# Two recurrent layers in halves: the other half's groups of work placed between the scan steps by a weight per group in place of their count

## The chip, the cores and the metric

One core of a Trainium2 chip. The metric is the device time of one execution in microseconds (us), the median of several runs. TensorE (PE) multiplies matrices, VectorE (DVE) works element by element and scans, ScalarE (ACT) applies functions, GpSimd (POOL) helps with element work, SyncE (SP) issues the transfers. Every engine takes its own instructions strictly in the order in which they are written, and waits on semaphores for the others.

## The reference, cut to what matters

Four layers run one after the other on x (4 sequences of 256 tokens, 256 channels): a cross-attention with a small MLP, two recurrent layers of the RWKV kind, and a cross-attention layer with an MLP. The change touches the order of work in the two recurrent layers alone. One of them, in short:

```python
xa = _ln(x, ln1_w, ln1_b)
sx = previous token's xa - xa
xxx = tanh((xa + sx * maa_x) @ maa_w1)          # 5 x 32 numbers per token
xk, xw, xv, xr, xg = (xa + sx * (maa_stack[j] + xxx[j] @ maa_w2[j]) for j in range(5))
w = exp(-exp(time_decay + tanh(xw @ td_w1) @ td_w2))
r, k, v, g = xr @ Wr.T, xk @ Wk.T, xv @ Wv.T, silu(xg @ Wg.T)
def step(s, rkvw):                               # over the 256 tokens; heads of 8 channels
    a = k_t[..., :, None] * v_t[..., None, :]
    out = einsum('bhi,bhij->bhj', r_t, u * a + s)
    return a + w_t[..., :, None] * s, out
og = groupnorm(out) * gn_w + gn_b
x1 = x + og * g @ Wo.T
xc = _ln(x1, ln2_w, ln2_b)                       # then a token shift as above
x = x1 + sigmoid(xr2 @ Wfr.T) * (square(relu(xk2 @ Wfk.T)) @ Wfv.T)
```

## The kernel before

Channels lie on the 128 partitions (two channel tiles), tokens along the free dimension. The batch is cut into two halves of two sequences each (512 tokens), and the halves run out of phase: while one half goes through its scan, the other half does the dense work that lies before and behind its own.

**The scan** of a half is 16 steps: two channel tiles by eight value lanes. The scan over the 256 tokens is one VectorE instruction, so a step is short:

- a "spread" on TensorE (L936, two matmuls: the high and the low part of v) copies one lane of v to all partitions of its head. Two PSUM banks are used in turn, so the spread of step n+1 may run while step n is worked on; it waits only until VectorE has read the bank of step n-1
- on VectorE a tiny start-state instruction (L1360), the product with k from PSUM (L1362) and the scan (L1370)
- on GpSimd the product with r (L2113)
- a "reduce" on TensorE (L948, one fp32 product that the trace records as two matmuls), which adds the lane into the output bank; ahead of the first reduce of each channel tile stands one more product of the same shape (L946).

In the order of the program a step has two places, an even one (2n) and an odd one (2n+1). At place 2n VectorE gets the start state and the product of step n, and TensorE the spread of step n+1 and the reduce of step n-2. At place 2n+1 VectorE gets the scan and GpSimd its product. Place 0 also issues the first two spreads; place 32, the last, issues reduces 14 and 15. `rwkv_step` in each engine's block writes this.

**The groups** of the other half are named pieces of work; each engine's `rwkv_part` writes its share of a group. Ahead of the scan: `we`, `n1a` to `n1c` (layer norm: statistics on VectorE L1408 to L1413, the root on ScalarE L1784, L1417 and L1420 on VectorE, eight transposes on TensorE L868, two ScalarE evictions L1790), `shift1` (VectorE L1379, L1383), `z` (TensorE L878, tanh on ScalarE L1795), `lora0` to `lora4` (TensorE L891), `mix0` to `mix4` (VectorE L1433, L1438), `prod0` to `prod4` (TensorE L901, with ScalarE evictions), `bon1` (VectorE L1442), `bon2` (TensorE L924) and `bon3` (VectorE L1448, L1451, which makes the bonus term and the low part of v that the half's own scan starts from). Behind the scan: `g0` (ScalarE reads the scan's output L1825, L1826), `g1` (TensorE L1018, then ln and exp on ScalarE L1830, L1833), `g2` (VectorE L1456, L1460), `wo` (TensorE L1031), `x1` (VectorE L1465, L1484), a second layer norm `n2a` to `n2c` with the same lines, `shift0` (VectorE L1379, L1383), `fk` (TensorE L1038), `fr` (L1049, sigmoid on ScalarE L1857), `fv` (L1059) and `x2` (VectorE L1472, L1474, L1484). For the first half, eight small groups `pk0` to `pk3` and `pv0` to `pv3` prepare the last layer's bias terms (TensorE L824 to L852, ScalarE).

**The four phases.** The scan of a half runs beside these groups: phase 1 (layer 1, half 0: beside it 16 places of groups ahead of half 1's scan), phase 2 (layer 1, half 1: the groups behind half 0's scan, then half 0's groups ahead of the scan of layer 2), phase 3 (layer 2, half 0: the same for half 1, without `pk` and `pv`) and phase 4 (layer 2, half 1: the groups behind half 0's last scan). What stands behind half 1's last scan runs alone at the end, beside the first projections of the last layer.

**What sets the order** is written out by hand in `places()` (L107 to L122): for each phase it takes the list of groups and the 32 places, and puts group number k at a place in proportion to k; the groups of a place stand behind the step's own instructions on every engine. `PLACES` is then read by the loop of each engine's `rwkv()` (TensorE L1062, VectorE L1486, ScalarE L1859, GpSimd L2117).

Of the kernel before, what the change touches and what calls it, by code (L numbers as in the profile page):

```python
# [90 lines left out]
STEPS = CT * S8  # L91
# [3 lines left out]
def before_steps(r, h):  # L95
    names = ["we n1a", "n1b", "n1c", "shift1", "z lora0", "mix0", "lora1 prod0", "mix1", "lora2 prod1", "mix2", "lora3 prod2",
             "mix3", "lora4 prod3", "mix4 bon1", "prod4 bon2", "bon3"]
    return [[(n, r, h) for n in x.split()] for x in names]


def after_steps(r, h):
    names = ["g0", "g1"] + ([f"pk{k}" for k in range(PK_PARTS)] if h == 0 else []) + ["g2", "wo", "x1", "n2a", "n2b", "n2c"]
    names += ([f"pv{k}" for k in range(PK_PARTS)] if h == 0 else []) + ["shift0", "fk", "fr", "fv", "x2"]
    return [[(n, r, h) for n in x.split()] for x in names]


def places():  # L107
    out = [(None, x) for x in before_steps(0, 0)]
    phases = [((0, 0), before_steps(0, 1)), ((0, 1), after_steps(0, 0) + before_steps(1, 0)),
              ((1, 0), after_steps(0, 1) + before_steps(1, 1)), ((1, 1), after_steps(1, 0))]  # L110
    for (r, h), groups in phases:
        for k in range(2 * STEPS):
            lo, hi = (len(groups) * x // (2 * STEPS) for x in (k, k + 1))
            out.append(((r, h, k), [y for x in groups[lo:hi] for y in x]))
        out.append(((r, h, 2 * STEPS), []))


    between = {"g2": ["cx", "cw"], "wo": ["kp0", "kp1"], "n2b": ["kh0", "kh1", "kl0", "kl1"], "n2c": ["kp2", "kp3"],
               "shift0": ["kh2", "kl2", "kh3", "kl3"]}
    for x in after_steps(1, 1):  # L120
        out += [(None, x)] + [(None, [(n, 1, 1)]) for n in between.get(x[-1][0], ())]
    return out  # L122


PLACES = places()


# [2191 lines left out]
```

## Time and profile before

| | us |
|---|---|
| median of 3 runs (1969.43 to 1971.28) | 1970.26 |
| the profiled execution's own time | 1970.21 |
| its span | 1968.4 |
| PE busy in the span | 1791.2 (91%) |
| DVE busy | 1418.1 (72%) |
| ACT busy | 952.0 (48%) |
| POOL busy | 549.7 (28%) |

The four phases lie between 437.9 and 766.4 us from the start of the span, a sixth of it; a timeline by engine and the busy times of stretches are the views to read them by. Idle time stands in square brackets behind an instruction, with the engine and line that ended it.

### The profile page before, as it was taken

To read this page: it belongs to the slowest core of one execution; us is meant where nothing else is said; L and a number is where in the kernel's file an instruction comes from. 1 tells how busy PE (TensorE), PEld (TensorE's weight loads), DVE (VectorE), ACT (ScalarE), POOL (GpSimd) and SP (SyncE) were. 2 spreads that over 40 slices of the span, in tenths; PEclk is the share of its full clock that TensorE was granted. 3 is DMA by queue.
4 is the path that set the end of the run, shared out by engine and by line. 5 is a ranking of instruction groups with operands and counts; after the bars stand their busy time and mean duration, and the time that the engine had idled before them with its cause. 6 is when DMAs were issued, how large, how long until landed. Compare 5 with 4: busy or idle time off the path is not lost.

```text
span 1968.4 us, 31038 instructions
## 1 busy us (share of the span) xinstructions
PE 1791.2 (91%) x10160; PEld 1374.7 (70%) x10160; DVE 1418.1 (72%) x3152; ACT 952.0 (48%) x2055; POOL 549.7 (28%) x976
## 2 busy tenths in 40 slices
PE   6988998989887886799999999998999999999969
PEld 4555555634443443589888988896898889888858
DVE  6666772159967686578788887876787878887864
ACT  2544563131333233455555555554555555555542
POOL 3000001003311135043434343431434343434240
PEclk9999999989999998899999999998999999999989
DMA  3000002020200011000000000000000000000000
GB/s 141 6 11 17 1 2 107 14 93 0 86 0 0 0 44 62 14 15 18 21 15 21 8 21 13 21 9 14 9 23 15 21 9 21 19 16 8 24 22 22
DMA packets 18507, 48.42 MB, mean 25 GB/s; under 512 B 2292, under 2 KB 8823, under 8 KB 16631
## 3 DMA queue, kind: packets, MB, share of 16 engines
q1 hardware_dynamic: 18424, 47.34, 7.3%
q8 instruction: 49, 0.80, 0.2%
q14 instruction: 34, 0.28, 0.0%
HBM read 46.22 MB, written 1.05 MB: 24 GB/s over the span
## 4 chain that ended last, share of the span: by engine, by line
PE 51%; DVE 6%; ACT 3%; issue 3%; DVEq 0%; POOL 0%; ACTq 0%
PE psum L968 43%; PE psum L1094 5%; ACT arena L1892 1%; DVE small L1537 1%; DVE a_probs_low L1567 1%; DVE x_by_token L1562 1%; PE psum L632 1%; PE psum L1038 0%; PE psum L1174 0%; DVE small L1549 0%; PE psum L1210 0%; DVE small L1547 0%; PE psum L1059 0%; DVE small L1543 0%; DVE arena L1258 0%
## 5 line engine op out<-in xcount | busy, mean ns | idle before, releaser
L2031 POOL TENSOR_TENSOR arena<-arena,small 128x32 f32<-128x32 f32 x256 | 61.2, 239 | 679.0 <-DVE small L1549 679.0
L1892 ACT ACTIVATE arena<-psum,small 128x512 f32<-128x512 f32 x256 | 175.7, 686 | 111.4 <-DVE small L1543 108.0
L1567 DVE TENSOR_TENSOR a_probs_low<-psum,a_probs_high 128x512 fp32r<-128x512 f32 x256 | 176.1, 689 | 0.5 <-ACT a_probs_high L1901 0.5
L1537 DVE TENSOR_REDUCE small<-psum 128x1 f32<-128x512 f32 x256 | 174.5, 682 | 1.7 <-PE psum L968 1.7
L2032 POOL TENSOR_SCALAR arena<-arena,small 128x480 f32<-128x480 f32 x256 | 170.8, 667 | 0.0
L968 PE MATMUL psum<-a_probs_high,a_values_high 128*128 128x256 f32 x512 | 147.4, 288 | 20.5 <-DVE a_probs_low L1567 14.4
L1762 ACT ACTIVATE a_keys_high<-psum,arena 128x512 fp32r<-128x512 f32 x128 | 88.0, 688 | 154.6 <-PE psum L968 154.6
L2113 POOL TENSOR_TENSOR arena<-arena 128x512 f32<-128x512 f32 x64 | 80.1, 1253 | 286.0 <-DVE arena L1370 217.6
L1094 PE MATMUL psum<-selections,arena 128*128 128x128 f32 x1024 | 153.0, 272 | 0.5 <-POOL arena L2032 0.5
L1901 ACT ACTIVATE a_probs_high<-psum 128x512 fp32r<-128x512 f32 x256 | 151.4, 592 | 1.5
L968 PE MATMUL psum<-a_value_weights_high,ctx_high 128*128 128x256 f32 x512 | 145.5, 284 | 0.0
L968 PE MATMUL psum<-a_probs_high,a_values_low 128*128 128x256 f32 x512 | 144.6, 282 | 0.0
L968 PE MATMUL psum<-a_probs_low,a_values_high 128*128 128x256 f32 x512 | 144.2, 282 | 0.0
L968 PE MATMUL psum<-a_value_weights_high,ctx_low 128*128 128x256 f32 x512 | 144.1, 281 | 0.0
L968 PE MATMUL psum<-a_value_weights_low,ctx_high 128*128 128x256 f32 x512 | 143.8, 281 | 0.0
L1760 ACT ACTIVATE a_values_high<-psum 128x512 fp32r<-128x512 f32 x128 | 76.5, 598 | 136.8 <-PE psum L968 136.7
L1735 ACT ACTIVATE arena<-psum 128x512 f32<-128x512 f32 x192 | 108.5, 596 | 56.9 <-PE psum L773 53.6
L1094 PEld LDWEIGHTS psum<-selections,arena 128*128 128x128 f32 x1024 | 121.2, 140 | 14.2 <-POOL arena L2032 1.0
L1393 DVE SCALAR_TENSOR_TENSOR a_keys_low<-psum,arena,a_keys_high 128x512 fp32r<-128x512 f32 x128 | 95.7, 749 | 32.3 <-ACT a_keys_high L1762 32.1
L968 PEld LDWEIGHTS psum<-a_probs_high,a_values_high 128*128 128x128 f32 x512 | 96.6, 189 | 31.0 <-issue 28.4
L968 PE MATMUL psum<-a_keys_high,a_queries_high 128*128 128x512 f32 x256 | 108.3, 423 | 5.7 <-ACT arena L1892 3.4
L1555 DVE TENSOR_TENSOR a_heads_low<-psum,a_heads_high 128x256 fp32r<-128x256 f32 x128 | 54.3, 424 | 79.4 <-ACT a_heads_high L1897 79.4
(279 smaller groups left out, 5046.8 us busy)
## 6 DMA issues: line engine op xcount, KB each, us to landing
arena<-in_wp SPq DMA_DIRECT2D x32, 257.0 KB, 2.6
arena<-in_w SPq DMA_DIRECT2D x4, 1024.0 KB, 6.1
ctx_by_channel<-in_wqt SPq DMA_DIRECT2D x2, 2048.0 KB, 11.2
ctx_by_channel<-in_wof SPq DMA_DIRECT2D x2, 2048.0 KB, 8.4
arena<-in_wv SPq DMA_DIRECT2D x16, 256.0 KB, 2.7
arena<-in_wo SPq DMA_DIRECT2D x32, 128.0 KB, 2.0
rwkv_weights<-in_rw SPq DMA_DIRECT2D x1, 3040.0 KB, 9.8
arena<-in_rw SPq DMA_DIRECT2D x1, 3040.0 KB, 9.9
```

Of the source, the lines that this page charges most:

```text
L968: ins = mm(out, x[u], y[v], start=k == 0 and j == 0, stop=k == len(lhsTs) - 1 and j == len(PARTS) - 1)
L1094: ins = pe.transpose(PS[:, T_BANKS[n % 2], k * P:(k + 1) * P], P3[:, n % 4, k * P:(k + 1) * P], IDENT)
L1393: ins = dve.scalar_tensor_tensor(dst, bank, WB[p][:, WHICH[what]:WHICH[what] + 1], high.bitcast(F32), ALU.add, ALU.subtract)
L1537: dve.tensor_reduce(small(0, n, p), PS[:, n % 2, :], AX.X, ALU.max).then_inc(a_mx, 1)
L1567: dve.tensor_tensor(PT3[n // 2 % 2][1][:, :, cols], PS[:, T_BANKS[n % 2], :].rearrange("p (k n) -> p k n", k=KT3), PT3[n // 2 % 2][0][:, : ...
L1735: A(PT0[c % 4][:, r, :], PS[:, 4 + t % 2, :], ACT.Exp, scale=1.0 / D0).then_inc(p_exp, 1)
L1760: ins = A(dst, bank.rearrange("p (k n) -> p k n", k=2), ACT.Copy)
L1762: ins = A(dst, bank, ACT.Identity, bias=WB[p][:, WHICH[what]:WHICH[what] + 1])
L1892: A(P3[:, n % 4, :], PS[:, n % 2, :], ACT.Exp, bias=small(1, n, p), scale=SCALE3, accum_out=small(2, n, p)).then_inc(a_exp, 1)
L1901: A(PT3[n // 2 % 2][0][:, :, (n % 2) * P:(n % 2 + 1) * P], PS[:, T_BANKS[n % 2], :].rearrange("p (k n) -> p k n", k=KT3), ACT.Copy).then_i ...
L2032: pool.tensor_scalar(row[:, LEAD:], row[:, LEAD:], rec, 1.0, ALU.mult, ALU.mult).then_inc(a_p, 1)
L2113: pool.tensor_tensor(by_batch(H.RS[it % 2]), H.SE[it % 2][:, :, 0:T], by_batch(H.RC[:, ct, :]), ALU.mult).then_inc(r_rs[h], 1)
```

## The change

A table WORK gives each group a weight by the first four letters of its name (1 where it has none). For each phase the weights are summed along the list, and a group's place is 32 times the share of the weight that stands ahead of it.

```diff
+WORK = {"z": 7, "lora": 3, "prod": 7, "mix0": 3, "mix1": 3, "mix2": 3, "mix3": 3, "mix4": 3, "bon1": 3, "bon3": 6,
+        "shif": 5, "g1": 4, "g2": 5, "wo": 4, "x1": 3, "x2": 4, "fk": 7, "fr": 4, "fv": 4, "n1b": 2, "n2b": 2}
...
+        sums = [sum(WORK.get(y[0][:4], 1) for x in groups[:k] for y in x) for k in range(len(groups) + 1)]
+        at = [2 * STEPS * sums[k] // sums[-1] for k in range(len(groups))]
         for k in range(2 * STEPS):
-            lo, hi = (len(groups) * x // (2 * STEPS) for x in (k, k + 1))
-            out.append(((r, h, k), [y for x in groups[lo:hi] for y in x]))
+            out.append(((r, h, k), [y for x, place in zip(groups, at) if place == k for y in x]))
```

No instruction is added or taken away; groups and steps change places. The places (before, then now) of the groups that the prediction speaks of:

| | phase 1 | phase 2 | phase 3 | phase 4 |
|---|---|---|---|---|
| g2 | | 6, 1 | 3, 1 | 10, 5 |
| wo | | 6, 3 | 4, 2 | 12, 8 |
| x1 | | 7, 3 | 5, 3 | 13, 10 |
| n2a, n2b | | 8 and 9, 4 | 6 and 7, 3 and 4 | 15 and 16, 12 and 13 |
| shift0 | | 14, 6 | 9, 4 | 25, 17 |
| fk, fr, fv | | 15, 16, 17; now 7, 9, 9 | 11, 12, 13; now 6, 7, 8 | 27, 28, 30; now 20, 24, 27 |
| x2 | | 18, 10 | 14, 9 | 31, 29 |
| n1a, n1b | 1 and 3, 0 | 19, 11 and 12 | 15 and 16, 10 | |
| shift1 | 7, 1 | 21, 12 | 18, 11 | |
| z, lora0 | 9, 3 | 22, 13 | 19, 12 | |
| mix4 | 27, 25 | 30, 27 | 29, 27 | |
| prod4, bon2 | 29, 27 | 31, 28 | 30, 28 | |
| bon3 | 31, 29 | 31, 30 | 31, 30 | |

First place: VectorE at the end of phase 2 and the start of phase 3 (line numbers of the changed kernel are 7 higher; the scan L1370 prints as a SCALAR_TENSOR_TENSOR here). Before:

```order
L1442 SCALAR_TENSOR_TENSOR arena<-arena,channel_vectors 128x512 x2
L1370 SCALAR_TENSOR_TENSOR arena<-arena 128x514
L1448 TENSOR_TENSOR arena<-psum,arena 128x512 x2
L1451 TENSOR_TENSOR r_v_low_60<-arena,r_v_high_59 128x512 x2
L1360 TENSOR_TENSOR arena<-start_states 128x2
L1362 TENSOR_TENSOR arena<-psum,arena 128x2x256
```

Now:

```order
L1449 SCALAR_TENSOR_TENSOR arena<-arena,channel_vectors 128x512 x2
L1367 TENSOR_TENSOR arena<-start_states 128x2
L1369 TENSOR_TENSOR arena<-psum,arena 128x2x256
L1377 SCALAR_TENSOR_TENSOR arena<-arena 128x514
L1367 TENSOR_TENSOR arena<-start_states 128x2
L1369 TENSOR_TENSOR arena<-psum,arena 128x2x256
L1455 TENSOR_TENSOR arena<-psum,arena 128x512 x2
L1458 TENSOR_TENSOR r_v_low_60<-arena,r_v_high_59 128x512 x2
L1377 SCALAR_TENSOR_TENSOR arena<-arena 128x514
L1367 TENSOR_TENSOR arena<-start_states 128x2
L1369 TENSOR_TENSOR arena<-psum,arena 128x2x256
```

The last scan (step 15) stood ahead of `bon3` (L1448, L1451) and now stands behind it, and a whole step more follows `bon1` (L1442).

Second place: VectorE at the start of phase 2, from the first step's scan to `g2` (L1456, L1460). Before:

```order
L1370 SCALAR_TENSOR_TENSOR arena<-arena 128x514
L1360 TENSOR_TENSOR arena<-start_states 128x2
L1362 TENSOR_TENSOR arena<-psum,arena 128x2x256
L1370 SCALAR_TENSOR_TENSOR arena<-arena 128x514
L1360 TENSOR_TENSOR arena<-start_states 128x2
L1362 TENSOR_TENSOR arena<-psum,arena 128x2x256
L1370 SCALAR_TENSOR_TENSOR arena<-arena 128x514
L1360 TENSOR_TENSOR arena<-start_states 128x2
L1362 TENSOR_TENSOR arena<-psum,arena 128x2x256
L1456 SCALAR_TENSOR_TENSOR arena<-arena,channel_vectors 128x512 x2
L1460 SCALAR_TENSOR_TENSOR arena<-arena,channel_vectors 128x512 x2
L1370 SCALAR_TENSOR_TENSOR arena<-arena 128x514
```

Now:

```order
L1377 SCALAR_TENSOR_TENSOR arena<-arena 128x514
L1463 SCALAR_TENSOR_TENSOR arena<-arena,channel_vectors 128x512 x2
L1467 SCALAR_TENSOR_TENSOR arena<-arena,channel_vectors 128x512 x2
L1367 TENSOR_TENSOR arena<-start_states 128x2
L1369 TENSOR_TENSOR arena<-psum,arena 128x2x256
L1377 SCALAR_TENSOR_TENSOR arena<-arena 128x514
```

`g2` followed the scans of steps 0 to 2 and the product of step 3; now it follows the scan of step 0.

Third place: TensorE at the start of phase 1, from the norm's transposes (L868) to `lora0` (L891). Before:

```order
L868 MATMUL psum<-selections,arena 128x128 x8
L936 MATMUL psum<-r_v_high_59,spread 128x512
L936 MATMUL psum<-r_v_low_60,spread 128x512
L948 MATMUL psum<-arena,selections 128x512
L936 MATMUL psum<-r_v_high_59,spread 128x512
L936 MATMUL psum<-r_v_low_60,spread 128x512
L948 MATMUL psum<-arena,selections 128x512
L878 MATMUL psum<-arena,rwkv_weights 128x512 x2
L878 MATMUL psum<-arena,rwkv_weights 32x512 x2
L891 MATMUL psum<-arena,rwkv_weights 128x512 x2
```

Now:

```order
L875 MATMUL psum<-selections,arena 128x128 x8
L943 MATMUL psum<-r_v_high_59,spread 128x512
L943 MATMUL psum<-r_v_low_60,spread 128x512
L885 MATMUL psum<-arena,rwkv_weights 128x512 x2
L885 MATMUL psum<-arena,rwkv_weights 32x512 x2
L898 MATMUL psum<-arena,rwkv_weights 128x512 x2
```

Spreads up to step 5 and reduces up to step 2 stood ahead of `lora0`; now spreads up to step 2 and no reduce stand there.

## Rows read from the trace of the kernel before

**Rows 1.** Four phases: length, busy PE, PEld, DVE, ACT, POOL; PEclk, DMA share, GB/s

```profile
437.90:506.50 68.60, 62.19 (x148) 27.82 (x149) 61.99 (x90) 15.40 (x24) 21.81 (x19) 0.90 0.00 0
506.50:606.80 100.30, 86.57 (x291) 42.24 (x289) 73.67 (x132) 32.38 (x52) 20.22 (x24) 0.95 0.12 42
606.80:705.70 98.90, 82.05 (x216) 40.69 (x217) 72.47 (x132) 30.89 (x47) 19.29 (x18) 0.93 0.00 0
705.70:766.40 60.70, 49.44 (x209) 27.24 (x210) 51.61 (x89) 16.34 (x28) 22.88 (x22) 0.97 0.19 70
```

**Rows 2.** Timeline of PE, heads of phases 1 and 2 (start, us, what, [idle before])

```profile
454.46 5.47 PE L878 MATMUL psum<-arena,rwkv_weights 128*128 128x512 f32 x8 [2.64 <-DVE arena L1383]
...
538.00 5.26 PE L1038 MATMUL psum<-arena,rwkv_weights 128*128 128x512 f32 x8 [2.81 <-DVE arena L1383]
```

**Rows 3.** Timeline of PE, second part of phase 2 and the seam

```profile
564.93 5.47 PE L878 MATMUL psum<-arena 128*128 128x512 f32 x8 [2.64 <-DVE arena L1383]
571.08 1.98 PE L891 MATMUL psum<-arena 128*128 128x512 f32 x4 [0.68 <-ACT arena L1795]
...
585.15 0.50 PE L936 MATMUL psum<-r_v_high,spread 128*128 128x512 f32 x1
...
585.71 1.02 PE L948 MATMUL psum<-arena,selections 128*128 128x512 f32 x2
586.57 1.88 PE L891 MATMUL psum<-arena 128*128 128x512 f32 x4
588.28 3.60 PE L901 MATMUL psum<-arena 128*128 128x512 f32 x8
...
602.87 1.88 PE L924 MATMUL psum<-arena,selections 128*128 128x512 f32 x4
604.59 1.88 PE L948 MATMUL psum<-arena,selections 128*128 128x512 f32 x4
606.78 0.47 PE L936 MATMUL psum<-r_v_high,spread 128*128 128x512 f32 x1 [0.31 <-issue]
```

**Rows 4.** Timeline of DVE, steps of phase 1

```profile
438.66 0.69 DVE L1362 TENSOR_TENSOR arena<-psum,arena 128x512 f32<-128x512 f32 x1 [0.77 <-PE psum L936]
...
447.20 1.23 DVE L1370 TENSOR_TENSOR_SCAN arena<-arena 128x514 f32<-128x514 f32 x1
...
449.17 1.71 DVE L1370 TENSOR_TENSOR_SCAN arena<-arena 128x514 f32<-128x514 f32 x1
```

**Rows 5.** Timeline of DVE, head of phase 2

```profile
514.95 2.07 DVE L1456 SCALAR_TENSOR_TENSOR arena<-arena,channel_vectors 128x512 f32<-128x512 f32 x2
...
523.28 0.14 DVE L1360 TENSOR_TENSOR arena<-start_states 128x2 f32<-128x2 f32 x1
...
555.54 0.21 DVE L1408 COPY arena<-shift_rows 128x2 f32<-128x2 f32 x2
...
557.26 0.18 DVE L1417 RECIPROCAL token_rstd<-token_std 128x4 f32<-128x4 f32 x1 [0.36 <-ACT token_std L1784]
```

**Rows 6.** Timeline of DVE, seam between phases 2 and 3, and head of phase 3

```profile
600.74 1.22 DVE L1370 TENSOR_TENSOR_SCAN arena<-arena 128x514 f32<-128x514 f32 x1
604.00 1.48 DVE L1448 TENSOR_TENSOR arena<-psum,arena 128x512 f32<-128x512 f32 x2 [2.04 <-PE psum L924]
605.40 1.28 DVE L1451 TENSOR_TENSOR r_v_low<-arena,r_v_high 128x512 fp32r<-128x512 f32 x2
...
613.41 1.42 DVE L1456 SCALAR_TENSOR_TENSOR arena<-arena,channel_vectors 128x512 f32<-128x512 f32 x2 [1.34 <-ACT arena L1833]
```

**Rows 7.** Groups by line, phases 1 to 4: GpSimd's product (busy, mean ns, idle)

```profile
L2113 POOL TENSOR_TENSOR arena<-arena 128x512 f32<-128x512 f32 x64 | 80.1, 1253 | 286.0 <-DVE arena L1370 217.6 <-PE psum L948 68.5
```

**Rows 8.** Timeline of PE, head of phase 3

```profile
662.00 3.82 PE L878 MATMUL psum<-arena 128*128 128x512 f32 x8 [1.44 <-DVE arena L1383]
```

**Rows 9.** Timeline of DVE, the last groups of phase 4

```profile
755.33 0.69 DVE L1362 TENSOR_TENSOR arena<-psum,arena 128x512 f32<-128x512 f32 x1 [1.56 <-PE psum L936]
...
762.14 0.42 DVE L1472 TENSOR_TENSOR arena<-psum,arena 128x256 f32<-128x256 f32 x1 [4.81 <-PE psum L1059]
```

## The prediction, made before the changed kernel was run

> **What bounds the kernel now.** I read the busy times by phase first, then the timelines of TensorE and VectorE side by side, then the idle times with what ended them. The four phases last 68.6, 100.3, 98.9 and 60.7 us; TensorE is busy for 62, 87, 82 and 49 of them, VectorE for 62, 74, 72 and 52 [rows 1]. No engine fills a phase; each phase has two kinds of stretch, and that is what decides here.
>
> The **head** of a phase is a chain that hops between engines: layer norm, shift, the long products. There TensorE waits: 2.64 us for the shift ahead of `z` in phase 1, 2.81 ahead of `fk` in phase 2 [rows 2], 2.64 again ahead of `z` [rows 3]. `z` and `fk` then run at the lower clock: 5.47 and 5.26 us for eight matmuls, which take 3.60 when TensorE has not been idle [rows 2, 3].
>
> The **dense part** begins at `lora0`. In phase 2 TensorE goes from 571.08 to 606.78, 35.7 us, with 0.31 us of idle time at its end (the timeline shows no other gap of its size between these rows) [rows 3]. There VectorE waits for TensorE, for instance 2.04 us for `bon2` ahead of `bon3` [rows 6]. A scan step that stands in the dense part costs TensorE time; one in a head mostly fills TensorE's holes, but costs VectorE time in the chain. The change moves steps from heads to dense parts, so I price one against the other.
>
> **Price of a step.** On TensorE in the dense part: from its spread at 585.15 to `lora` at 586.57 is 1.42 us; the reduce alone is 585.71 to 586.57, 0.86 [rows 3]. The first reduce of a channel tile has one more product of the same shape, 0.86. On VectorE: from scan to scan 447.20 to 449.17, 1.97 us; the second scan took 1.71 in place of 1.23, so up to 2.45 [rows 4]. GpSimd's product takes 1.25 on average [rows 7].
>
> **Heads, what they give back.**
> - Phase 1. From `n1a` to `z` the chain took 555.54 to 564.93, 9.4 us, in phase 2 [rows 3, 5], with one step inside that hides in the wait for the norm's evictions. In phase 1 it now starts behind the first product, 438.66 + 0.69 [rows 4], so `z` starts at 448.8 in place of 454.46: -5.7 [rows 2]. If the scan inside (1.23) did lengthen the row's chain after all, it is -6.9. I take -6.0, nearer to the row.
> - Phase 2. `g2` now follows one scan, but its input comes from ScalarE: in phase 3, where VectorE waits for it (1.34 us), it starts 613.41 - 606.8 = 6.6 us into the phase [rows 6]. So here at 513.1 in place of 514.95: -1.9 [rows 5]. VectorE does nothing in that wait, and the steps behind it wait too. From the end of `x1` (523.28) to `fk` (538.0) two steps fewer stand in VectorE's queue, 2 x 1.97 = -3.9 [rows 2, 4, 5]; the round trip for the root, 0.36 [rows 5], now has no scan over it: +0.4. Sum -5.4; with 2.45 a step and no round trip to pay -6.8; I take -6.0, between the two, as some of these scans ran beside GpSimd.
> - Phase 3. `g2` gains nothing, as it waits for ScalarE already [rows 6]. One step fewer ahead of `fk`, -2.0, and the root +0.4: -1.6. Bounds -2.0 and +0.8: the step that stood between `fk` and `fr` now stands behind `fr`, so TensorE waits for the sigmoids there.
>
> Together -13.6.
>
> **Dense parts, what they take.** By the orders, steps not yet issued on TensorE when `lora0` starts are 3 more in phase 1, 5 more in phase 2, 3 more in phase 3, and the extra product moves along in phases 1 and 2: 3 x 1.42 + 0.86 = 5.1; 5 x 1.42 + 0.86 = 8.0; 3 x 1.42 = 4.3 [rows 3]. Together +17.4, all of it on the path if TensorE has no hole there. In phase 1 `prod4` also waits for `mix4`: three steps (4.3) stand on TensorE between `prod3` and `prod4`, while VectorE needs a product, a scan and `mix4` (0.69, 1.23, its four operations at the 2.68 of `bon3`'s four [rows 6], and the spread ahead, 0.56): 5.2. So +1.0 with the hop between the engines.
>
> On the row, TensorE's 35.7 us are filled by instructions [rows 3]. The Trainium skill, "Perfetto Trace Analysis", section "Identifying the Most-Contended Engine", says that busy matmul time does not show how near TensorE is to its limit, since matmuls are pipelined, and asks for the weight loads' busy share. Here that is 42.24 of 100.3 us [rows 1]. By that rule the dense part could take the steps in for nothing, and the sum would be 1963.5 (third rival).
>
> **Seams, what they cost.** Scan 15 now stands behind `bon3` at the end of phases 1 to 3. Before, `bon2` started at 602.87 and the next phase at 606.78: 3.91 us, since scan 15 was long done and only `bon3` was awaited. Now: `bon2` to `bon3` 1.13 (604.00 - 602.87), `bon3` 2.68 (to 605.40 + 1.28), scan 1.23, GpSimd's product 1.25, the last reduce 0.86, and only then, in TensorE's order, the next phase's spread [rows 3, 4, 6, 7]: 7.15, so +3.2. One reduce (0.86) that stood ahead of `bon2` now lies in this time: +2.4 net, in phase 1 alike (one product more, but a whole step in the shadow). Three seams: +7.2. The lower bound is 0, if the wait is covered in a way I do not see; the upper +3.2 each.
>
> **Phase 4.** It paces itself on VectorE until `shift0`; then VectorE idles 1.56 and 4.81 us behind the last groups [rows 9]. Seven steps in place of three now stand behind `shift0` and fill these 6.4. Against that, product, scan, GpSimd and the last reduce (0.69 + 1.23 + 1.25 + 0.86 = 4.0) come after `x2`, and VectorE waits about 1 us for spreads behind `fk` and `fr`: -1.3; bounds -4 and +3. The groups behind half 1's last scan keep their order and cost nothing new.
>
> **Sum.** -13.6 + 17.4 + 1.0 + 7.2 - 1.3 = +10.7 on the profiled execution's 1970.21, which stands at the median of the runs (1970.26): **1980.9 us**. By phase: +2.5, +4.4, +5.1, -1.3.
>
> **Rivals.**
> 1. *The clock falls at the new waits.* Each seam leaves TensorE idle for some 2 to 3 us, as ahead of `z` (2.64, then 5.47 us for work of 3.60: 1.9 lost) [rows 3]; in phase 3 `z` after 1.44 us of idle time took only 3.82 [rows 8] and might take 5.47. Three times 1.9 and 1.65: +7.4, 1988.3. Against: behind a seam the next thing waits for ScalarE anyway.
> 2. *The seams cost nothing:* without their 7.2 it is 1973.7, no difference that counts. For: `bon3` itself need not change; against: the order on VectorE.
> 3. *TensorE takes the moved steps in for free* (the other side): the dense part is bound by the hops between `lora` and `mix` and not by TensorE, so 17.4 falls away: 1963.5. It decides if a moved step costs TensorE less than some 0.2 us. Against: 0.31 us of idle in 35.7 [rows 3]; for: three steps now stand between a `mix` and the next `lora` in places, which gives VectorE time.
> 4. *The heads keep their length,* because they are set by latencies that no step lies on: the 13.6 are not given back, 1994.5. Against: VectorE is busy 62 of 68.6 us in phase 1 [rows 1] with steps in front of the chain. The Trainium skill, "Perfetto Trace Analysis", section "Optimization Strategy", advises to interleave stretches whose most contended engine differs; the change takes scan steps out of the stretch where TensorE has holes. By that rule alone this rival's time follows.
>
> That the change does not do what it says is out: the orders show the moves.
>
> **How the numbers follow.** My forecast 0.52, rival 1 0.15, rival 2 0.15, rival 3 0.12, rival 4 0.06. A difference of 0.2% (3.9 us) is about what measurements of this kernel can tell from none. Slower: 0.52 + 0.15 + 0.06 = 0.73; same 0.15 (rival 2); faster 0.12. The range leaves out rivals 3 and 4 (0.18) and takes in the others with the bounds: 1970 (rival 2 with phase 4 at -4) to 1990 (rival 1 with phase 3 at its upper bound): **1970 to 1990**.
>
> **What would show it.** In the new timeline: `z` of phase 1 near 448.8; in phase 2 VectorE idle some 3.5 us ahead of `g2`, ended by ScalarE's exp, and `z` some 6 us earlier in the phase than before; phases of about 71, 105, 104 and 59 us; and at each seam some 3 us of TensorE idle time, ended by GpSimd's product. I am wrong if the dense parts do not grow by the moved steps (`lora0` to the phase's end in phase 2 stays near 36 us in place of some 46), or if the seams show no wait.

## The result, and the profile after

The changed kernel takes 1987.4 us, the median of 4 runs (1986.11 to 1989.56), against 1970.77 of the kernel before in the same session (1969.43 to 1972.24): a ratio of 1.0085, 95% interval 1.0068 to 1.0103, so 16.6 us slower. The prediction was 1980.9, slower, in a range of 1970 to 1990. The profiled execution took 1986.11 us with a span of 1984.3; TensorE is busy for 1796.1 us of it, VectorE for 1414.7.

The windows of the four phases, in the columns of [rows 1], each from the first spread of its scan to that of the next, the last one to the end of its last reduce:

```profile
436.79:509.58 72.79, 62.04 (x148) 26.90 (x149) 57.23 (x90) 15.52 (x24) 20.62 (x17) 0.91 0.00 1
509.58:612.64 103.06, 87.63 (x291) 43.69 (x289) 72.13 (x132) 32.20 (x51) 21.54 (x24) 0.91 0.12 41
612.64:715.75 103.11, 83.07 (x218) 42.85 (x217) 73.21 (x132) 31.05 (x46) 20.40 (x21) 0.91 0.00 0
715.75:781.40 65.65, 52.66 (x211) 29.32 (x210) 55.01 (x89) 16.63 (x28) 24.53 (x25) 0.92 0.21 75
```

Against 68.59, 100.27, 98.92 and 60.71 us, cut in the same way, the phases grew by 4.2, 2.8, 4.2 and 4.9 us, 16.1 together: the whole loss lies in them. TensorE's busy time grew by only 5 us in the span; the rest is waiting, and the granted clock fell in phases 2 to 4 (0.95, 0.93, 0.97 before).

The timeline of TensorE shows the heads (start, us, what, idle before; the lines of the changed kernel are 7 higher):

```profile
446.16 6.38 PE L885 MATMUL psum<-arena,rwkv_weights 128*128 128x512 f32 x8 [2.98 <-DVE arena L1390]
...
496.78 3.70 PE L908 MATMUL psum<-arena,rwkv_weights 128*128 128x512 f32 x8 [1.24 <-DVE arena L1445]
...
519.98 5.26 PE L1038 MATMUL psum<-rwkv_weights,arena 128*128 128x256 f32 x16 [0.85 <-DVE arena L1467]
...
561.27 5.18 PE L885 MATMUL psum<-arena 128*128 128x512 f32 x8 [3.97 <-DVE arena L1390]
567.13 1.98 PE L898 MATMUL psum<-arena 128*128 128x512 f32 x4 [0.68 <-ACT arena L1802]
...
605.51 1.88 PE L931 MATMUL psum<-arena,selections 128*128 128x512 f32 x4
607.23 1.88 PE L955 MATMUL psum<-arena,selections 128*128 128x512 f32 x4
611.69 1.94 PE L955 MATMUL psum<-arena,selections 128*128 128x512 f32 x2 [2.58 <-POOL arena L2120]
612.64 1.42 PE L943 MATMUL psum<-r_v_high,spread 128*128 128x512 f32 x1
```

`z` of phase 1 (446.16) starts 9.37 us into the phase in place of 16.5, `lora0` of phase 2 (567.13) 57.55 in place of 64.57: the heads gave time back. The last four rows are the seam between phases 2 and 3. `bon2` (605.51) is followed by reduces; then TensorE stands still for 2.58 us until GpSimd's last product, and the last reduce takes 1.94 us where its like took 1.02. From `bon2` to the next phase's spread are 7.13 us, before 3.91 [rows 3].

The same seam on VectorE, and `g2` behind the two seams of phases 2 and 3:

```profile
517.06 1.41 DVE L1463 SCALAR_TENSOR_TENSOR arena<-arena,channel_vectors 128x512 f32<-128x512 f32 x2 [3.55 <-ACT arena L1840]
...
606.64 1.48 DVE L1455 TENSOR_TENSOR arena<-psum,arena 128x512 f32<-128x512 f32 x2 [1.42 <-PE psum L931]
608.04 1.28 DVE L1458 TENSOR_TENSOR r_v_low<-arena,r_v_high 128x512 fp32r<-128x512 f32 x2
609.24 1.22 DVE L1377 TENSOR_TENSOR_SCAN arena<-arena 128x514 f32<-128x514 f32 x1
...
619.79 1.42 DVE L1463 SCALAR_TENSOR_TENSOR arena<-arena,channel_vectors 128x512 f32<-128x512 f32 x2 [3.22 <-ACT arena L1840]
```

The scan at 609.24 is step 15. It could have run while VectorE waited 1.42 us for `bon2`, but it stands behind `bon3` in the order; before, it was done ahead of that wait [rows 6].

What the wait does to the clock, in windows of the same seam (columns as above; the last three numbers are granted clock, DMA share and GB/s):

```profile
605.50:609.10 3.60, 3.60 (x9) 1.33 (x7) 2.36 (x4) 1.57 (x3) 0.42 (x1) 1.00 0.00 0
609.10:611.70 2.60, 0.02 (x2) 0.01 (x1) 1.42 (x3) 0.00 (x0) 1.09 (x1) 1.00 0.00 0
611.70:615.10 3.40, 3.40 (x6) 2.02 (x7) 0.58 (x1) 1.42 (x3) 0.00 (x0) 0.52 0.00 0
615.10:619.00 3.90, 2.46 (x7) 1.03 (x5) 1.34 (x2) 3.49 (x4) 1.27 (x1) 0.98 0.01 2
```

TensorE is full at 1.00 until 609.1, does nothing for 2.6 us, and then gets 0.52, which is the lower level, 1.2 GHz, for the last reduce and the next phase's four spread products.

Phase 4, the one that went against its forecast, on TensorE:

```profile
752.90 0.79 PE L943 MATMUL psum<-r_v_high,spread 128*128 128x512 f32 x1 [3.24 <-DVE arena L1369]
...
753.92 1.91 PE L953 MATMUL psum<-arena,selections 128*128 128x512 f32 x2
755.62 1.91 PE L955 MATMUL psum<-arena,selections 128*128 128x512 f32 x2
757.33 4.25 PE L1045 MATMUL psum<-arena 128*128 128x512 f32 x8
...
779.33 2.07 PE L955 MATMUL psum<-arena,selections 128*128 128x512 f32 x2 [2.97 <-POOL arena L2120]
```

and its granted clock around the first of these rows:

```profile
740.00:749.60 9.60, 7.63 (x52) 3.45 (x52) 9.35 (x15) 2.21 (x4) 3.99 (x3) 1.00 0.13 22
749.60:752.90 3.30, 0.06 (x1) 0.00 (x1) 3.25 (x6) 0.00 (x0) 0.00 (x0) 0.84 0.81 333
752.90:757.30 4.40, 4.40 (x6) 2.16 (x7) 4.18 (x7) 0.00 (x0) 1.09 (x1) 0.50 0.43 182
```

Two things are new here. Before, TensorE waited 4.98 us right ahead of `fk`, which then took 5.31. Now it waits 3.24 us for VectorE, which is at the shift, one scan step earlier, and the 4.4 us of work behind this wait run at 0.50: a first product and a reduce take 1.91 us each, which take 1.02 at the full clock, and `fk` behind them takes 4.25. And the phase ends with a seam of its own, 2.97 us, because the last step now stands behind `x2`.

### The profile page after: what moved, and what is told of

It reads as the page before. It is cut to its first block, busy times and chain, and to the rows that moved or that the text cites. A ratio compares the mean times of both kernels' runs of the same rounds, so it can differ in the third digit from the quotient of the medians.

```text
span 1984.3 us, 31038 instructions
## 1 busy us (share of the span) xinstructions
PE 1796.1 (91%) x10160; PEld 1380.2 (70%) x10160; DVE 1414.7 (71%) x3152; ACT 953.6 (48%) x2055; POOL 552.3 (28%) x976
## 4 chain that ended last, share of the span: by engine, by line
PE 49%; DVE 6%; ACT 3%; issue 3%; POOL 0%; DVEq 0%; ACTq 0%
PE psum L975 43%; PE psum L1101 5%; ACT arena L1899 1%; DVE small L1544 1%; DVE a_probs_low L1574 1%; DVE x_by_token L1569 1%; PE psum L639 0%; PE psum L1217 0%; DVE small L1556 0%; DVE small L1554 0%; DVE small L1550 0%; DVE a_rows_low L1503 0%; DVE arena L1265 0%; PE psum L1038 0%; ACT small L1900 0%
```

## The experiments

The theory after the result: the trade of heads against dense parts is about even; the loss is the seams, with phase 4's own, and the lower clock behind them. The rivals: the loss is the steps moved into the dense parts; or it is the new order of phase 4 itself. All phase lengths below are in us, cut as above.

| | phase 1 | phase 2 | phase 3 | phase 4 | sum |
|---|---|---|---|---|---|
| before | 68.59 | 100.27 | 98.92 | 60.71 | 328.49 |
| changed | 72.79 | 103.06 | 103.11 | 65.65 | 344.61 |
| bon3 last | 71.21 | 100.45 | 100.36 | 62.36 | 334.38 |
| phase 4 by number | 72.84 | 103.93 | 101.90 | 62.53 | 341.20 |
| x2 last | 72.86 | 103.96 | 101.90 | 62.63 | 341.35 |
| both last | 71.22 | 100.52 | 100.35 | 59.38 | 331.47 |
| warm seams | 72.70 | 99.17 | 101.82 | 61.06 | 334.75 |
| g2 later | 72.81 | 101.17 | 99.19 | 62.04 | 335.21 |
| before, warm | 66.94 | 98.44 | 94.99 | 59.12 | 319.49 |
| phase 4 alone | 68.60 | 100.26 | 98.92 | 59.35 | 327.13 |
| warm, phase 4 | 66.97 | 98.48 | 95.07 | 63.46 | 323.98 |
| mended | 68.59 | 99.85 | 99.41 | 59.34 | 327.19 |
| again | 72.84 | 104.12 | 101.95 | 65.58 | 344.49 |
| mended, warm | 66.96 | 98.88 | 95.16 | 63.46 | 324.46 |

**bon3 last.** The changed kernel with `bon3` of phases 1 to 3 at the last place, behind the last scan.

```diff
+        at = [2 * STEPS - 1 if y[0][0] == "bon3" else place for y, place in zip(groups, at)]
```

> The changed order with bon3 put back to place 31, behind scan 15, in phases 1 to 3; all else by weight. Theory (the seams cost): phases 2 and 3 of the changed kernel end with 7.1 and 7.3 us from bon2 to the next phase's first spread, before 3.9; phase 1 with 9.3, before 4.9. Put back, phases 2 and 3 give back 3.2 each and about 1 each of matmuls that no longer start at the lower clock, phase 1 about 2 plus 1 (its step 15 is still behind bon2): 9 to 12 us less than the changed kernel's 1987.4, so 1975 to 1978.5, and the TensorE waits of 2.6 us for GpSimd's product gone at all three seams. Rival (the moved steps cost everything, the seams hide): within 2 us of 1987.

Measured 1978.49, a ratio of 1.0039 (1.0025 to 1.0052): some 9 us came back. The dense parts, seams included, lost 1.5, 2.3 and 2.0 us; the heads of phases 2 and 3 lost 0.35 and 0.7, which is less than two profiles of the changed kernel differ by in these heads (see "Again"). The waits for GpSimd's product at the three seams are 1.44, 0.67 and 0.43 us, in place of 2.59, 2.58 and 2.58. Phase 4, in which nothing was edited, lost 3.3: the wait one step ahead of `fk` that was 3.24 us is 2.09 here, and `fk` runs in 3.60. So the total came to the edge of the expected range with the help of 3.3 us that the expectation did not name; phases 1 to 3 gave back 1.6, 2.6 and 2.8, where it had about 3, 4 and 4. In this run, what the seams delay or slow reached into the phases behind them.

**Phase 4 by number.** The changed kernel, with the old rule in phase 4 alone.

```diff
+        if (r, h) == (1, 1):
+            at = [max(k for k in range(2 * STEPS) if len(groups) * k // (2 * STEPS) <= n) for n in range(len(groups))]
```

> The changed order with phase 4 alone placed by number, as before. Theory (phase 4 is what the prediction missed): its length goes from 65.7 us back to about 61, so 1982 to 1983.5, 4 to 5 us less than the changed kernel. Rival (phase 4 is longer because it enters with a cold clock behind the seam of phase 3, whatever its own order): 1 to 2 us less at most.

Measured 1986.14, 1.0071 (1.0055 to 1.0087), which in the whole time can't be told from the changed kernel. In the phases: 62.53, 3.1 less, between the theory's 61 and what the rival allows. The same order takes 60.71 in the kernel before, so the phase is 1.8 us longer there for reasons that its order does not hold: 1.1 at its start, where the first spreads run at the lower clock behind the seam, and 0.7 in `fk`, 6.00 us for 5.31.

**x2 last.** The changed kernel with `x2` of phase 4 at the last place, behind the last scan.

```diff
+        at = [2 * STEPS - 1 if y[0][0] == "x2" and (r, h) == (1, 1) else place for y, place in zip(groups, at)]
```

> The changed order with x2 of phase 4 at place 31, behind scan 15. Theory A (phase 4 has a seam of its own: product and scan of step 15 stand behind x2, then GpSimd and a reduce at the lower clock, 2.97 us of TensorE wait): 4 to 6 us less than the changed kernel, 1981.5 to 1983.5, and phase 4 at 60 to 61 us. Theory B (the steps between shift0 and fk, 3.2 us of TensorE wait ahead of fk, make phase 4 longer): at most 1.5 us less.

Measured 1983.45, 1.0069 (1.0056 to 1.0082); phase 4 went from 65.65 to 62.63, not to the 60 to 61 of theory A. So its own seam costs 3.0 us of the phase's growth of 4.9, and something else the rest. The new order with `x2` last and the old order take the same time there (62.63 and 62.53).

**Both last.** The last group of every phase at the last place.

```diff
+        at = [2 * STEPS - 1 if x is groups[-1] else place for x, place in zip(groups, at)]
```

> The changed order with the last group of every phase at place 31 (bon3 in phases 1 to 3, x2 in phase 4). If the seams of all four phases are what costs and they add up: 13 to 17 us less than the changed kernel, 1970.5 to 1974.5, within 4 us of the kernel before: heads and dense parts then trade for nothing, +3 us at most. If the moved steps cost by themselves, it stays 6 us or more above the kernel before.

Measured 1972.87, 1.0009 (0.9999 to 1.0020). Of 16.1 us, 13.1 are gone by moving only the group that stands last in each phase. What is left, 3.0 us, lies behind `bon2`. From there to the next phase's spread it is still 2.9 us longer than before in phase 1 (7.75 for 4.87) and 1.0 and 1.3 longer in phases 2 and 3 (4.87 and 5.22 for 3.91), since `bon2` itself keeps its earlier place, and one step (phase 1) or one reduce (phases 2 and 3) more follows it; in phase 1 TensorE also waits 1.44 us for GpSimd there. Up to `bon2`, phases 1 to 3 are 0.8 us shorter than before, all together, and phase 4 is 1.3 shorter: the trade of heads against dense parts is about even. At the seam of phases 2 and 3 its TensorE shows:

```profile
605.89 1.12 PE L956 MATMUL psum<-arena,selections 128*128 128x512 f32 x2 [0.68 <-POOL arena L2121]
606.49 0.76 PE L944 MATMUL psum<-r_v_high,spread 128*128 128x512 f32 x1
```

The wait is 0.68 us in place of 2.58, and the reduce behind it takes 1.12 in place of 1.94.

**Warm seams.** The changed kernel with ten more matmuls in each seam's wait, between reduces 14 and 15. Here, and in the other kernels called warm, `keep_warm` adds products of the spread's shape whose results nobody reads (its second argument is the bank, its third the count); all other work stays.

```diff
+                    pe.wait_ge(r_ae[h], STEPS * (r + 1))
+                    keep_warm(h, 2, 10)
                     rwkv_reduce(r, h, it - 1)
```

> The changed order, with ten extra matmuls (fp32r, 128x512, 0.23 us each at the higher clock, into a PSUM bank that is free there, their result unused) on TensorE between reduces 14 and 15 of every phase, where it waits 2.6 to 3.0 us. If the lower clock is a part of the seam's price: the last reduce goes from 1.9 to 1.0 us, the next spreads and g1 run at the higher clock, 1 to 2 us less a seam, 4 to 7 us in all: 1980 to 1983.5. If the wait itself is the whole price: within 1.5 us of 1987.4, and the phases 1 to 3 keep their lengths of 72.8, 103.1 and 103.1.

Measured 1978.99, 1.0037 (1.0023 to 1.0050): 8 to 10 us came back (8.4 between the medians, 9.9 in the phases), more than was expected, though the order is that of the changed kernel. On TensorE, the seam of phases 2 and 3, `wo` of phase 2, and the place of phase 4 where the changed kernel waited 3.24 us:

```profile
521.27 3.72 PE L1044 MATMUL psum<-rwkv_weights,arena 128*128 128x256 f32 x16 [0.85 <-DVE arena L1473]
...
607.57 2.89 PE L959 MATMUL psum<-r_v_high,spread 128*128 128x512 f32 x10
610.71 1.13 PE L955 MATMUL psum<-arena,selections 128*128 128x512 f32 x2 [0.25 <-POOL arena L2126]
...
749.42 0.50 PE L943 MATMUL psum<-r_v_high,spread 128*128 128x512 f32 x1 [3.23 <-DVE arena L1375]
...
749.99 1.02 PE L953 MATMUL psum<-arena,selections 128*128 128x512 f32 x2
750.85 1.02 PE L955 MATMUL psum<-arena,selections 128*128 128x512 f32 x2
751.70 3.60 PE L1051 MATMUL psum<-arena 128*128 128x512 f32 x8
```

and the windows of that last place:

```profile
746.00:749.40 3.40, 0.20 (x1) 0.00 (x0) 3.37 (x6) 0.00 (x0) 0.00 (x0) 1.00 0.87 337
749.40:753.80 4.40, 4.38 (x11) 2.19 (x12) 4.16 (x7) 0.18 (x1) 1.87 (x2) 1.00 0.43 182
```

The added 2.89 us lie wholly in the wait, and the reduce behind takes 1.13. `wo` takes 3.72 in place of 5.26, and in phase 4 a wait as long as before (3.23) is followed by 1.00 in place of 0.50. So the lower clock has a part of 8 to 10 us in the 16. Not all of it belongs to the seams: with both groups last `wo` of phase 2 was slow as well (5.21), and warm seams beat that kernel by 1.35 in phase 2.

**g2 later.** The changed kernel, with `g2` to `z` of phases 2 and 3 two places later, so that one more step lies ahead of `g2`, where VectorE waits for ScalarE, and one fewer in the dense part.

```diff
+        if r != h:
+            names = [y[0][0] for y in groups]
+            at = [place + 2 if names.index("g2") <= n <= names.index("z") else place for n, place in enumerate(at)]
```

> The changed order with the groups g2 to z of phases 2 and 3 two places later, so that one scan step more stands ahead of g2 and one less in the dense part. VectorE waits 3.6 and 3.2 us ahead of g2 there. If a step that falls into this wait is free and a step in the dense part costs TensorE 1.4: phases 2 and 3 are 1 to 1.5 us shorter each (from about 103 to 101.5 to 102), 1984.5 in all. If a step's place does not matter (rival 3, free in the dense part): phases unchanged or up to 2 us longer each, since the head takes the step on.

Measured 1982.53, 1.0052 (1.0039 to 1.0066); phases 2 and 3 shrank by 1.9 and 3.9 (against the second profile of the changed kernel, under "Again", by 3.0 and 2.8, so only their sum is firm). From `lora0` to its end, phase 2 lost 1.7 us and phase 3 1.4. Of this 0.4 and 0.5 lie behind `bon2`, so one step fewer took 1.3 and 0.9 out of the dense parts (1.42 was the price of a step), and `lora0` of phase 2 starts no later for the step ahead of `g2` (57.35 us into the phase, 57.55 without). A step behind `lora0` costs most of its price, and in `g2`'s wait of phase 2 it is free. Phase 3's other 2.5 us came in its head, where `wo` takes 3.72 in place of 6.78, and phase 4, not edited, took 62.04 in place of 65.65. Its TensorE tells why:

```profile
709.37 1.12 PE L958 MATMUL psum<-arena,selections 128*128 128x512 f32 x2 [2.58 <-POOL arena L2123]
...
746.27 0.50 PE L946 MATMUL psum<-r_v_high,spread 128*128 128x512 f32 x1 [3.22 <-DVE arena L1372]
...
748.55 3.60 PE L1048 MATMUL psum<-arena 128*128 128x512 f32 x8
```

The seam ahead of it (2.58 us) and the wait in it (3.22) are as long as in the changed kernel, but the reduce at the seam takes 1.12, where it takes 2.07 in the changed kernel (at 714.67), and `fk` takes 3.60 and not 4.25. Behind the wait ahead of `fk` the clock did not fall (granted 1.00 from 746.20 to 752.00). Behind the seam it did, only later (0.54 from 711.20 to 714.50):

```profile
711.64 3.16 PE L1028 MATMUL psum<-arena,selections 128*128 128x512 f32 x4
```

These four matmuls of `g1` take 1.88 us in the changed kernel.

**Before, warm.** The kernel before, with unused matmuls ahead of the products that ran at the lower clock: `z`, `wo` and `fk`, in the order of the lines.

```diff
+                keep_warm(h, 2, {(0, 1): 9, (1, 0): 9, (1, 1): 4}.get((r, h), 0))
...
+                    keep_warm(h, 0, {(0, 1): 11, (1, 1): 30}.get((r, h), 0))
...
+                    keep_warm(h, 2, {(0, 0): 9, (0, 1): 17, (1, 0): 18}.get((r, h), 0))
```

> The kernel before, with extra unused matmuls (0.23 us each, 4 to 30 of them) on TensorE ahead of z, wo and fk, where it waits for VectorE in the heads and then runs at the lower clock. If the lower clock in the heads is on the path: z 5.5 to 3.6 us in phases 1 and 2, fk 5.3 to 3.6 in phases 2 to 4, wo 5.3 to 3.6 in phase 3 and behind the last phase: 8 to 13 us less than before, 1958 to 1964. If these matmuls hide behind other work: no difference beyond 2 us.

Measured 1962.52 (1960.91 to 1963.96), 0.9951 (0.9937 to 0.9965): the fastest kernel of the study. `z` of phase 1, on TensorE:

```profile
452.06 2.65 PE L953 MATMUL psum<-spread 128*128 128x512 f32 x9
455.27 3.82 PE L879 MATMUL psum<-arena,rwkv_weights 128*128 128x512 f32 x8 [0.57 <-DVE arena L1390]
```

It starts as far into the phase as before (16.53 us) and takes 3.82 us, not 5.47 [rows 2].

**Phase 4 alone.** The kernel before, with the weights in phase 4 only and `x2` last.

```diff
+        if (r, h) == (1, 1):
+            at = [2 * STEPS * sums[k] // sums[-1] for k in range(len(groups))]
+            at[-1] = 2 * STEPS - 1
```

> The kernel before with the weights in phase 4 alone, and x2 there at place 31. If the weights are right for phase 4 once its seam is gone: phase 4 at 59 to 60 us in place of 60.7, which the whole time can't tell from before (1969 to 1971). If the shorter phase 4 of the run with all last groups at place 31 came from its entry: 60.5 to 62.

Measured 1971.1, 0.9988 (0.9979 to 0.9997). Phase 4 takes 59.35, 1.4 less than before. TensorE of this kernel in phase 4, which began at 704.39:

```profile
741.02 0.50 PE L947 MATMUL psum<-r_v_high,spread 128*128 128x512 f32 x1 [1.66 <-DVE arena L1373]
...
743.30 3.60 PE L1049 MATMUL psum<-arena 128*128 128x512 f32 x8
...
761.38 2.36 PE L959 MATMUL psum<-arena,selections 128*128 128x512 f32 x4 [1.44 <-POOL arena L2124]
```

and `fk` of that phase in the kernel before, where the phase began at 705.70:

```profile
749.52 5.31 PE L1038 MATMUL psum<-arena 128*128 128x512 f32 x8 [4.98 <-DVE arena L1383]
```

`fk` starts 38.91 us into the phase in place of 43.82, 4.9 earlier, at the full clock. But from there to the end it takes 20.44 in place of 16.89: 3.55 go back. Without `fk` itself, which is 1.7 shorter, that stretch is 5.3 longer: three more steps (3 x 1.42 = 4.3) and a last wait of 1.44 us where 0.52 had been.

**Warm, with phase 4 by weights; the mended order; the mended order, warm.** The first joins the last two kernels. The second takes the changed order without what had been shown to cost; the third adds the unused matmuls to it.

```diff
+        names = [y[0][0] for y in groups]
+        if r != h:
+            at = [place + 2 if names.index("g2") <= n <= names.index("z") else place for n, place in enumerate(at)]
+        if (r, h) == (0, 0):
+            at = [max(k for k in range(2 * STEPS) if len(groups) * k // (2 * STEPS) <= n) for n in range(len(groups))]
+        at[-1] = 2 * STEPS - 1
```

> The order of before with the unused matmuls ahead of z, wo and fk (phases 66.94, 98.44, 94.99, 59.12 us, 0.9951 of before), and the weights in phase 4 alone with x2 at the last place (phase 4 59.35 there, 60.71 before). If the two gains in phase 4 are apart (the clock of fk, the filled idle time behind shift0): phases 1 to 3 unchanged, phase 4 at 57.8, the whole 1.3 us below 1962.5. If they are the same hole: phase 4 stays at 59.1, no difference.

> The changed order without what the earlier runs showed to cost: phase 1 by number as before, g2 to z of phases 2 and 3 two places later, the last group of each phase at the last place. No matmul is added. If what the single runs took off adds up (103.06 less 1.9 and 2.5, 103.11 less 3.9 and 2.75, 59.4 in phase 4): phases 68.6, 98.7, 96.5, 59.4, together 5.3 us below before: 0.9973, about 1966. If the two savings of phases 2 and 3 are the same steps (a step later in the head is one fewer behind bon3): 68.6, 100.4, 99.2, 59.4, together 0.9 below: no difference.

> The same mended order with the unused matmuls ahead of z, wo and fk that were tried with the order of before, where they took 1.7, 1.8, 3.9 and 1.6 us from the four phases (9.0). If order and clock are apart: 9.0 below the mended order without them, 1957 to 1958 if that comes to 1966. If the mended order leaves TensorE idle elsewhere, or idle for less, the extra matmuls are late or too many: a gain of 3 to 6 us only.

Measured 1965.8, 0.9966 (0.9952 to 0.9979); 1969.93, 0.9987 (0.9978 to 0.9995); 1968.94, 0.9979 (0.9969 to 0.9989). The first and the third missed both of their numbers; of their reasons one held, that there are too many matmuls for the mended order. The second came near its second expectation (68.6, 100.4, 99.2 and 59.4, no difference), by which the savings of phases 2 and 3 are the same steps. In the first, phase 4 took 63.46, where both halves of the expectation had 59.1 at most:

```profile
738.09 4.67 PE L962 MATMUL psum<-spread 128*128 128x512 f32 x18
742.60 3.60 PE L1054 MATMUL psum<-arena 128*128 128x512 f32 x8
```

With the weights, the reduces reach right up to `fk`, and there is no idle time ahead of it: the 18 matmuls (4.67 us) that hid in 4.98 us of waiting now stand on the path, and the phase is 4.1 us longer than with the weights alone. In the mended order phase 2 gained 0.4 us on the old order and phase 3 lost 0.5, so that what single edits took off does not add up, and phase 4's 1.4 is all that is left. Warm, it loses phase 4's gain in the same way and equals the old order elsewhere. No order tried here beats the old one with a warm TensorE.

**Again.** The changed kernel as it is, for a second profile: whether the fall of the clock ahead of `fk` is the kernel's or the execution's.

> The changed kernel once more, for a second profile. In the first, 3.24 us without work ahead of fk in phase 4 were followed by a granted clock of 0.50 and phase 4 took 65.65 us; with g2 later 3.22 us there were followed by fk at 3.60 and phase 4 took 62.04. If the fall belongs to the kernel (what its order makes TensorE do before): 65.6 again, fk at 4.2, the whole at 1986 to 1989. If it is chance of the execution: phase 4 at 62 to 63 with fk at 3.60, the whole some 3 us less, or a fall at another place.

Measured 1987.24, with phases of 72.84, 104.12, 101.95 and 65.58 us:

```profile
754.08 0.79 PE L943 MATMUL psum<-r_v_high,spread 128*128 128x512 f32 x1 [3.23 <-DVE arena L1369]
758.51 4.19 PE L1045 MATMUL psum<-arena 128*128 128x512 f32 x8
...
780.44 2.07 PE L955 MATMUL psum<-arena,selections 128*128 128x512 f32 x2 [2.97 <-POOL arena L2120]
```

The fall ahead of `fk` came again at the same place and of the same size, as it did with `x2` last, where the order is the same up to there (`fk` 4.20). That speaks for the kernel and against chance. The fall at the seam between phases 2 and 3 did not come again:

```profile
614.42 1.12 PE L955 MATMUL psum<-arena,selections 128*128 128x512 f32 x2 [2.58 <-POOL arena L2120]
```

After the same wait of 2.58 us the last reduce takes 1.12 and not 1.94, and the granted clock is 1.00 from 614.40 to 617.40. The head of phase 2 varied too: `lora0` starts 58.99 us into the phase, 57.55 in the first profile, as `z` takes 6.81 and not 5.18; `lora0` of phase 3 starts 56.27 us into its phase and not 57.45. Phases 2 and 3 are 1.1 longer and 1.2 shorter. Of single phases, differences of about 1 us therefore decide nothing; their sum is 344.49, 344.61 in the first.

## Why the prediction was right, and where it missed

The prediction's steps against the traces. A head ends at `lora0`; the seam is the growth from `bon2` to the next phase less the one reduce that moved there (0.86); the dense part is the rest.

| us | phase 1 | phase 2 | phase 3 | phase 4 | sum |
|---|---|---|---|---|---|
| heads, predicted | -6.0 | -6.0 | -1.6 | | -13.6 |
| heads, measured | -6.3 | -7.0 | -2.3 | | -15.6 |
| dense parts with `prod4`, predicted | +6.1 | +8.0 | +4.3 | | +18.4 |
| dense parts, measured | +6.9 | +7.5 | +4.0 | | +18.3 |
| seams, predicted | +2.4 | +2.4 | +2.4 | | +7.2 |
| seams, measured | +3.5 | +2.4 | +2.5 | | +8.4 |
| phase 4, predicted | | | | -1.3 | -1.3 |
| phase 4, measured | | | | +4.9 | +4.9 |

The sign and the range held. Phases 1 to 3 came to +11.2 where +12.0 was forecast; all of what the forecast lacked, 6 us, is phase 4. That the range held is in part luck: +4.9 lies outside the -4 to +3 given for phase 4, and the range reached up to 1990 for the sake of rival 1 with phase 3, not for this. (Its ends, added up from their terms, are 1971.0 and 1990.7.)

**Heads.** They gave back what was said, and rival 4 falls. `g2` of phase 2 behaves as predicted (VectorE idle 3.55 us, ended by ScalarE's exp), though it starts 7.5 us into the phase and not 6.6, as the phase begins at the lower clock (0.50 in its first 2.5 us). But -6.0 was near in phase 2 (-7.0, and -5.6 in the second profile) for a reason that I did not see: with warm seams `lora0` comes 3.5 us earlier still, so the row's -7.0 is a larger gain less a loss of clock, 1.5 of it in `wo` (5.26 for 3.72).

**Dense parts.** The price of 1.42 us a step held, and so did the extra product and the wait of `prod4` for `mix4` (1.24 us, forecast 1.0). `lora0` to the end of phase 2 is 45.5 us, forecast 46. Rival 3 falls, by these rows and by the later `g2`, which took 1.3 and 0.9 us out of two dense parts with one step each. The Trainium skill's rule ("Perfetto Trace Analysis", "Identifying the Most-Contended Engine") would have had room there, with weight loads busy for 18.95 of the 45.51 us; the trace shows that the moved steps were paid in full, 18.3 us for a forecast of 18.4.

**Seams.** In phases 2 and 3 they were sized to 0.1 us, for the cause given: GpSimd's product ends 2.58 us of TensorE idle time. In phase 1 the seam is 1.1 longer than forecast. There `bon3` stands one place earlier, at 29, and the product of step 15 follows it as well as the scan:

```profile
503.40 2.35 DVE L1458 TENSOR_TENSOR r_v_low<-arena,r_v_high 128x512 fp32r<-128x512 f32 x2
...
505.74 0.68 DVE L1369 TENSOR_TENSOR arena<-psum,arena 128x512 f32<-128x512 f32 x1
```

The scan starts at 506.50, 0.76 us after this product does, and from `bon2` to the end of `bon3` it is 0.7 longer than before; the forecast had called phase 1 alike. (`bon3`'s second operation, 2.35 us here, took 2.17 there before, so its length is not new.) Moving `bon3` back took 1.5, 2.3 and 2.0 us of the three seams off, so rival 2 falls.

**Phase 4: the step that failed.** The -1.3 was 6.4 us of VectorE's idle time filled, against about 1 for spreads and 4.0 behind `x2`. Without the tail it should have been -5.4; measured with `x2` last and no seam ahead it is -1.4. `fk` did come 4.9 us earlier, but I priced the steps behind it on VectorE alone. There TensorE works without a gap up to the last reduces, and three more steps cost it there what they cost in a dense part; with `fk` at the full clock set against them, 3.55 us go back. In the terms of the prediction, the wait of VectorE for spreads, put at about 1 us, is 3.1 there (0.37, 0.83 and 1.85, with phase 4 alone). The tail was forecast at 4.0 and measured at 3.0. The rest I had put at nothing: from 59.35 (phase 4 alone) to 65.65 are 6.3 us, of which 3.0 are the tail, 0.5 a later start of the step ahead of `fk`, 2.15 the stretch from that step to `fk` and 0.65 `fk` itself, both at the clock of 0.50 to 0.82 behind the wait of 3.24. In these terms: -1.4 + 3.0 + 3.3 = +4.9. Where that wait came without the fall of the clock (`g2` later), the phase took 62.04, near 59.35 + 3.0.

**Rival 1,** the clock, had 0.15, and its 1988.3 lies 0.9 from the result. Its cause is real: in the first profile TensorE is granted 0.50 to 0.57 in the first 2.3 to 2.5 us behind each seam, and keeping it at work in the seams' waits gives 8 to 10 us back. Its places and sizes were wrong, so that the nearness of its number is luck: `z` of phase 3 still takes 3.82 us, after 1.74 of waiting, and the second profile shows no fall at the seam of phases 2 and 3 and yet the same sum of the phases. Time at the lower level does not tell what is lost either: from the granted clocks it is about 41 us of the four phases before, 60 in the changed kernel and 55 with both groups last, which takes only 3.0 us longer than before. What it cost most was phase 4, at a wait that it does not name. The forecast and this rival were not alternatives: the result is the forecast's phases 1 to 3 and, in phase 4, a mis-sized sum plus this rival's mechanism.

## What to carry to other kernels

Spreading work by its share moves the last piece as well: first look at what stands last in each stretch, since a group placed ahead of the recurrence's last step puts that step's whole chain (scan, product, reduce) on the path; here moving it back took off 13 of 16 us. Price a moved step on every engine at its new place, not on the one that is idle at the old one. Idle time of TensorE can cost twice, by its length and by the clock behind it; filler work pays only while it fits the wait, and has to be sized anew whenever the order changes.

## What the runs showed of the hardware that was not expected

Waits of one length, at one place of the program, had different ends. At the step ahead of `fk` in phase 4, 3.24 us without work were followed by a granted clock of 0.50 (changed kernel), 3.23 by 1.00 (warm seams), and behind 3.22 (`g2` later) `fk` ran in 3.60. At the seam into phase 4, 2.58 us were followed by a reduce of 2.07 in the changed kernel and of 1.12 with `g2` later. So the length of the one wait ahead of a product does not tell what clock it gets. In the second profile of the changed kernel both of these falls came again, while the one at the seam of phases 2 and 3 did not (granted 1.00, after 2.58 us in both profiles). In the five profiles with this wait of 3.2 us (the changed kernel twice, `x2` last, warm seams, `g2` later) the clock fell there in the three in which the reduce of the seam ahead of the phase was slow too, and not in the two in which it was fast (no fall behind that seam with warm seams, a later one, 0.54 from 711.20 on, with `g2` later); whether the one fall brings the other was not tried, and some 3 us of phase 4's growth hang on it. The Trainium skill, "TensorE: Matmul & The Clock Gate", section "What's actually happening", says that how many matmuls run cold varies between runs of one kernel: the head of phase 2 varied so (`z` took 5.18 and 6.81 us), phase 4 did not.

Nine unused matmuls of 0.29 us each ahead of `z` (2.65 us, in a wait of 2.64) took 1.65 us off it. With such fillers at eight places, the kernel before became 0.5% faster, where the whole change of order had cost 0.85%.
